# A four-layer sequence model on one core: a reordered start, a second mixer in pairs of tiles, separate row picks, and last experts woven in earlier

## The diff under test

The first sequence's start is ordered anew: dt and its softplus come before x and z, the mean square of the normalised rows is worked out from the variance on GpSimd instead of by four Square passes of ScalarE, the cumulated sums go to DRAM from two queues, and the head pairs begin at step 4 instead of 7. For the other sequences the start is spread over other steps. The second mixer takes its 4 tiles two at a step, and its gate is `tanh(x / 2) + 1` with the halves put into `half_d` and `drive_w` (the plus one on GpSimd). The row fetches are pieces of their own ("pick"); those of sequences 2 and 3 land in memory of block 2's weights, in buffers of their own, and the transposed input of the last experts moves there too (`hT_last`). The last experts of sequences 0 and 1 stand at steps 67 and 76 instead of 77 and 86, those of 2 and 3 at 89 and 98 instead of 95 and 104, among the picks and the second mixer of sequences 2 and 3.

```diff
-FIRST_PAIR = 7
+FIRST_PAIR = 4
...
         first = FIRST_PAIR + g * PAIRS
-        begin = first - FIRST_PAIR - (2 if g else 0)
-        for n, kind in enumerate(("stat", "xn", "norm0", "turn0", "zx", "soft", "sums")):
-            pieces.append((begin + n, (kind, g)))
+        begin = first - 9 if g else 0
+        for n, kinds in enumerate((("stat",), ("xn",), ("norm0",), ("turn0", "dt0", "soft", "x0", "sums", "z0"), ("xtok",))
+                                  if g == 0 else
+                                  (("stat",), ("xn",), ("norm0",), ("turn0",), ("dt0", "x0", "z0"), ("soft", "xtok"), ("sums",))):
+            pieces += [(begin + n + i / 10, (kind, g)) for i, kind in enumerate(kinds)]
...
-    within = ["silu1", "ff", "down", "blocks", "expert1", "out2", "turn", "route0", "route1", "rows1", "rank", "dt1", "in1", "out1",
-              "step1", "scan1", "sq", "seen", "norm", "slots", "scatter", "comb0", "add"]
+    within = ["silu1", "scan1", "ff", "down", "blocks", "expert1", "out2", "turn", "route0", "route1", "rows1", "rank", "step1", "dt1",
...
         unit(ROUTE0_AT[g], ("seen", "e", g), ("norm", "e", g), ("turn", "e", g), ("route0", g))
...
         unit(MIXER1_AT[g], ("seen", "n", g), ("norm", "n", g), ("turn", "n", g))
         for c in range(INNER):
-            unit(MIXER1_AT[g] + 3 + c, ("in1", g, c), ("silu1", g, c), ("dt1", g, c), ("step1", g, c), ("scan1", g, c))
-        unit(MIXER1_AT[g] + 3 + INNER + 4, ("out1", g), ("seen", "N", g), ("add", "N", g))
+            unit(MIXER1_AT[g] + 3 + c // 2 * 2, ("in1", g, c), ("silu1", g, c), ("dt1", g, c), ("step1", g, c), ("scan1", g, c))
...
-ROUTE0_AT, RANK_AT, BLOCKS_AT, COMB0_AT = [15, 24, 33, 42], [28, 46], [39, 54], [54, 55, 70, 71]
-MIXER1_AT, EXPERTS1_AT = [57, 61, 74, 78], [77, 86, 95, 104]
+ROUTE0_AT, RANK_AT, BLOCKS_AT, PICK_AT, COMB0_AT = [15, 24, 33, 42], [28, 46], [36, 53], [51, 52, 68, 69], [51, 52, 72, 74]
+MIXER1_AT, EXPERTS1_AT = [54, 59, 75, 82], [67, 76, 89, 98]
...
+        accs += [w_in[:, i * WIDE:(i + 1) * WIDE].rearrange("p (t n) -> p t n", t=TILES) for i in range(2)]
...
-        picked = wide_mem[:, 0:2 * WIDE].rearrange("p (t n d) -> p t n d", t=TILES, n=2)
+        picked = [mem.rearrange("p (t n d) -> p t n d", t=TILES, n=2) for mem in (
+            wide_mem[:, 0:2 * WIDE], wide_mem[:, 0:2 * WIDE], w_in[:, 2 * WIDE:4 * WIDE], w_in[:, 4 * WIDE:6 * WIDE])]
...
+        hT_last = [w_in[:, (6 + i) * WIDE:(7 + i) * WIDE].rearrange("p (k n) -> p k n", k=KD) for i in range(2)]
...
-            return hT_later[(TURN["turn", layer, g] - N_SEQ) % 3]
+            return hT_last[g % 2] if layer == "p" else hT_later[LATER_TURN["turn", layer, g] % 3]
...
+        def store_sums(e, g, chunks):
+            for t in range(TILES):
+                for r in chunks:
+                    e.dma_start(cum_rows[g, :, r, :, t, :], row_sums[g % 2][t * HEADS:(t + 1) * HEADS,
+                                                                        r * CHUNK:(r + 1) * CHUNK]
+                                ).then_inc(rows_out[g], 16)
...
                                              for k in range(KD)], slice(t * HEADS, (t + 1) * HEADS))
                     ins.then_inc(sig, 1)
-                    if g == 0:
+                elif kind in ("x0", "z0"):
+                    hT = hT0[g % 2]
+                    name, col = ("x", COL_X) if kind == "x0" else ("z", COL_Z)
+                    if g == 0 and kind == "x0":
                         e.wait_ge(load["zx"], 16)
-                    for name, col in (("z", COL_Z), ("x", COL_X)):
-                        for k in range(KD):
-                            psum, sig = take_bank(e, (name, g, k))
-                            product(psum, [(w_in0[:, j, col + k * P:col + (k + 1) * P], hT[:, j, :])
-                                           for j in range(KD)]).then_inc(sig, 1)
-                elif kind == "soft":
+                    for k in range(KD):
+                        psum, sig = take_bank(e, (name, g, k))
...
                 kind, g = piece[0], piece[-1]
-                if kind in ("xn", "sq"):
+                if kind == "sq":
                     st = stats_of(piece)
                     for t in range(TILES):
-                        if kind == "xn":
-                            e.wait_ge(xn_done, tile_of(g, t) + 1)
-                        elif t == 0:
+                        if t == 0:
...
-                    n = TURN[piece]
                     dst = hT0[g % 2] if kind == "turn0" else hT_of(piece[1], g)
                     scale = {"turn0": "norm1", "m": "norm2"}.get(kind if kind == "turn0" else piece[1])
-                    before = TURN_PIECE.get(n - 2 if n < N_SEQ + 2 else n - 3)
-                    if n == N_SEQ + 2:
+                    if kind == "turn0":
+                        if g >= 2:
+                            wait_written(e, *end_of_hT(("turn0", g - 2)))
+                    elif piece[1] == "p":
+                        if g == 0:
+                            e.wait_ge(added, TILES * (ADD["add", "E", 1] + 1))
+                            for i in range(2):
+                                e.wait_ge(sorted_out[2 + i], 16 * len(range(i, BLOCK_PAIRS, 2)))
+                        if g >= 2:
+                            wait_read(e, *end_of_hT(("turn", "p", g - 2)))
+                    elif LATER_TURN[piece] < 2:
+                        wait_written(e, *end_of_hT(("turn0", LATER_TURN[piece] + N_SEQ - 2)))
+                    elif LATER_TURN[piece] == 2:
...
+                    if g == 0:
+                        wait_read(e, "cums", g)
+                        store_sums(e, g, (1,))
...
-                    e.activation(gated1[n % 8], psum[:, :], ACT.Sigmoid).then_inc(free, 1)
+                    e.activation(gated1[n % 8], psum[:, :], ACT.Tanh, scale=0.5).then_inc(free, 1)
...
                     e.activation(dk[n % 3], dt1[n % 3], ACT.Exp, scale=neg_a[:, c:c + 1]).then_inc(decays1, 1)
                 elif kind == "route1":
                     psum, free = wait_written(e, "route1", g)
-                    if g == 0:
-                        e.wait_ge(added, TILES * (ADD["add", "E", LAST] + 1))
                     e.activation(route[g][:, :, 4, :],
                                  psum[:, 0:TILES * EXPERTS].rearrange("p (t e) -> p t e", t=TILES),
-                                 ACT.Sigmoid).then_inc(free, 1)
...
                     for t in range(TILES):
+                        if kind == "norm0":
+                            e.wait_ge(xn_done, tile_of(g, t) + 1)
...
                 elif kind == "comb0":
-                    r, y = route[g], accs[g % 2]
+                    r, y = route[g], accs[g]
                     for t in range(TILES):
-                        e.wait_ge(rows_picked[t], 32 * (g + 1))
-                        after(e.tensor_scalar(y[:, t, :], picked[:, t, 0, :], r[:, t, 4, 3:4], None, ALU.mult))
-                        e.scalar_tensor_tensor(out=y[:, t, :], in0=picked[:, t, 1, :], scalar=r[:, t, 4, 4:5],
+                        e.wait_ge(rows_picked[g % 2 * TILES + t], 32 * (g // 2 + 1))
+                        after(e.tensor_scalar(y[:, t, :], picked[g][:, t, 0, :], r[:, t, 4, 3:4], None, ALU.mult))
+                        e.scalar_tensor_tensor(out=y[:, t, :], in0=picked[g][:, t, 1, :], scalar=r[:, t, 4, 4:5],
                                                in1=y[:, t, :], op0=ALU.mult, op1=ALU.add).then_inc(combined, 1)
...
                     e.wait_ge(scan1, n + 1)
-                    e.scalar_tensor_tensor(out=xc[n % 5], in0=xc[n % 5], scalar=param("d1", c), in1=dt1[n % 3],
+                    e.scalar_tensor_tensor(out=xc[n % 5], in0=xc[n % 5], scalar=half_d[:, c:c + 1], in1=dt1[n % 3],
                                            op0=ALU.mult, op1=ALU.add).then_inc(y1, 1)
...
-                    src, scale = (7, 1.0) if piece in VAR else (10, 1.0 / D)
-                    if piece in VAR:
-                        e.wait_ge(var_done, VAR[piece] + 1)
+                    if kind == "xn":
+                        first = stats_of(("stat", g))
+                        e.wait_ge(root_done, ROOT["stat", g] + 1)
+                        e.tensor_tensor(st[:, :, 10], first[:, :, 7], first[:, :, 8], ALU.mult).then_inc(mean_square, 1)
+                        e.wait_ge(mean_square, 2 * g + 1)
+                        e.tensor_tensor(st[:, :, 11], st[:, :, 10], first[:, :, 8], ALU.mult).then_inc(mean_square, 1)
+                        e.wait_ge(mean_square, 2 * g + 2)
+                        e.tensor_scalar(st[:, :, 9], st[:, :, 11], 1.0, EPS, ALU.mult, ALU.add).then_inc(root_half, 1)
...
                                 ap=sort[a]["index"][:, n * HT + t:n * HT + t + 1], axis=0), rows, None
                                 ).then_inc(scattered[a], 16)
-                elif kind == "comb0":
+                elif kind == "pick":
                     a = g // 2
                     if g % 2 == 0:
```

(86 more changed lines are left out.)

12 lines of the change are left out of this document (10 added, 2 removed).

## The computation

```python
# block 1: state-space mixer, then a gated feed-forward
h = rmsnorm(u, norm1_w); zxbcdt = h @ in_proj_w.T          # z 256, x 256, B and C 32 heads x 64, dt 32
xBC = causal_conv1d(xBC, conv_w, conv_b)                   # 4 taps
cum = cumsum(-softplus(dt)) by chunk; scores = tril(exp(cum_i - cum_j)) * (C_i . B_j)
y = scores @ x + exp(cum) * C . (state before the chunk) + D * x
h = (y * silu(z + z_bias)) @ out_proj_w.T + u
block1 = h + (silu(r @ gate_w.T) * (r @ up_w.T)) @ down_w.T,  r = rmsnorm(h, norm2_w)
# block 2: 8 experts, the top 2 of each token, weights by softmax
top2(x @ w_router); y_e = square(relu(x @ w_fc[e])) @ w_proj[e]; block2 = sum of 2 weighted y_e
# block 3: second mixer, 512 inner channels
X = silu(conv(x @ in_proj_w.T)); gate = sigmoid(x @ gate_proj_w.T)
dt = softplus(X . dt_w + dt_b); s = scan(exp(-dt * exp(A_log)), dt * B * X)
block3 = ((C * s + D * X) * gate) @ out_proj_w.T
# block 4: 8 experts (bf16 products), the top 2 by sigmoid(x @ gate.T) + bias, and a shared one
h = silu(xb @ w1e.T) * (xb @ w3e.T); block4 = sum of 2 (h @ w2e.T) + shared(x)
```

## Where the time went without the edit

| what | value |
|---|---|
| time, median of 3 runs | 1260.09 us (1258.54 to 1260.68) |
| the profiled execution's own time, and its span | 1260.73 us, 1258.8 us |
| busy over the span: TensorE, VectorE, ScalarE, GpSimd | 1024.3, 720.8, 508.9, 408.2 us |
| TensorE busy in 0 to 60 us, and its clock by 15 us slice | 33.8 us; 1.00, 1.00, 0.89, 0.84 |
| TensorE busy in 60 to 740 us | 628.8 of 680 us, clock 0.97 |
| TensorE and ScalarE busy in 860 to 900 us | 33.62 and 37.54 of 40 us, clock 1.00 |
| TensorE busy in 900 to 930, 930 to 960, 960 to 990 us | 10.19, 9.21, 9.02 of 30 us each; clock 0.70, 0.62, 0.60 |
| TensorE and ScalarE busy in 1020 to 1050 us | 24.18 and 27.98 of 30 us, clock 0.94 |
| TensorE busy in 1120 to 1160, 1160 to 1200 us | 33.60, 37.72 of 40 us; clock 0.72, 0.71 |

### Its profile

The page is one execution under the profiler, slowest core; times in us unless marked ns, Lnnn a source line. Parts: engine busy times, 40 slices in busy tenths (PEclk is TensorE's granted clock), DMA queues, the critical chain, the costliest instruction groups (busy, mean ns, idle before and its releaser), DMA issues.

```text
span 1258.8 us, 20928 instructions
## 1 busy us (share of the span) xinstructions
PE 1024.3 (81%) x8076; PEld 614.0 (49%) x8076; DVE 720.8 (57%) x1486; ACT 508.9 (40%) x859; POOL 408.2 (32%) x467
## 2 busy tenths in 40 slices
PE   4798998989899998899998786598612686689985
PEld 2455555555455665566565575465312332353342
DVE  1587888779877987223442431444645446747653
ACT  3354544555364444123121232169910579512120
POOL 1437072625443463001224106511256202311111
PEclk9899999999999998899999888799866788777776
DMA  7201024111202240300001355220011000000000
GB/s 277 73 28 44 24 65 141 42 45 48 56 27 49 58 135 22 144 1 1 1 18 49 110 138 182 78 80 27 21 33 34 0 0 1 0 1 17 17 17 17
DMA packets 52529, 66.70 MB, mean 53 GB/s; under 512 B 16976, under 2 KB 38096, under 8 KB 51792
## 3 DMA queue, kind: packets, MB, share of 16 engines
q1 hardware_dynamic: 48928, 55.40, 14.1%
q0 software_dynamic: 3504, 9.97, 2.8%
HBM read 49.22 MB, written 15.60 MB: 51 GB/s over the span
## 4 chain that ended last, share of the span: by engine, by line
PE 47%; DVE 17%; issue 12%; POOL 8%; ACT 5%; DMA 4%; SPq 4%; DVEq 0%; POOLq 0%; ACTq 0%
PE bank L412 28%; PE dots_mem L412 4%; PE bank L631 4%; DVE area L959 3%; PE dots_mem L574 3%; DVE stats L967 2%; POOL wide L1355 2%; SPq L1438 2%; DVE rowB L959 2%; PE bank L425 2%; PE dots_mem L489 2%; PE bank L495 1%; POOL X L1378 1%; PE bank L507 1%; DMA quad_mem<-cum_rows 1%
## 5 line engine op out<-in xcount | busy, mean ns | idle before, releaser
L412 PE MATMUL bank<-hT,w_in 128*128 128x512 f32 x576 | 269.8, 615 | 8.2 <-DVE rowB L959 7.2
L959 DVE SCALAR_TENSOR_TENSOR area<-bank,params,area 128x511 f32<-128x511 f32 (+2 forms) x213 | 158.2, 743 | 38.7 <-ACT area L724 38.0
L412 PEld LDWEIGHTS bank<-hT,w_in 128*128 128x128 f32 x576 | 107.7, 196 | 125.2 <-issue 112.6
L959 DVE SCALAR_TENSOR_TENSOR rowB<-bank,params,rowB 128x511 f32<-128x511 f32 (+2 forms) x192 | 142.3, 741 | 42.8 <-ACT rowB L724 42.4
L1292 POOL TENSOR_TENSOR area<-area,consts 128x512 f32<-128x512 f32 x64 | 82.2, 1284 | 182.2 <-DMA area<-cum_rows 182.1
L1282 POOL TENSOR_SCALAR stats<-stats 128x4 f32<-128x4 f32 x40 | 8.7, 217 | 366.8 <-DVE stats L971 303.4
L412 PE MATMUL bank<-hT,y_mem 128*128 128x512 f32 x192 | 94.7, 626 | 9.4 <-DVE down_mem L959 4.0
L631 PE MATMUL bank<-w_in,quad_mem 128*128 x368 | 95.8, 405 | 3.4 <-issue 1.7
L724 ACT ACTIVATE rowB<-bank,params 128x512 f32<-128x512 f32 x64 | 49.7, 776 | 101.3 <-PE bank L412 101.2
L631 PEld LDWEIGHTS bank<-w_in,quad_mem 128*128 128x128 f32 x368 | 69.9, 202 | 17.0 <-issue 8.2
L724 ACT ACTIVATE area<-bank,params 128x512 f32<-128x512 f32 x71 | 55.1, 776 | 55.1 <-PE bank L412 55.1
(11 more groups left out here) (206 smaller groups left out, 1876.0 us busy)
## 6 DMA issues: line engine op xcount, KB each, us to landing
area<-cum_rows SPq DMA_DIRECT2D x128, 128.0 KB, 3.1
quad_mem<-sorted_rows SPq DMA_DIRECT2D x22, 256.0 KB, 3.0
expert_rows<-quad_mem SPq DMA_DIRECT2D x22, 256.0 KB, 2.2
w_in<-in_w_in SPq DMA_DIRECT2D x9, 512.0 KB, 7.4
sorted_rows<-quad_mem SPq DMA_DIRECT2D x1, 2944.0 KB, 11.3
X<-in_x SPq DMA_DIRECT2D x4, 512.0 KB, 10.5
quad_mem<-cum_rows SPq DMA_DIRECT2D x16, 128.0 KB, 3.4
y_mem<-quad_mem SPq DMA_DIRECT2D x128, 16.0 KB, 1.9
```

The costliest lines, as they stand in the source:

```text
L412: ins = e.matmul(psum[:, cols], lhsT, rhs, start=(i == 0), stop=(i == len(pairs) - 1))
L959: ins = e.scalar_tensor_tensor(out=dst[:, s:SEQ], in0=banks[b][:, 0:SEQ - s], scalar=w(TAPS - 1 - s), in1=dst[:, s:SEQ], op0=ALU.mult, op1 ...
```

## Forecast, written ahead of the run

The prediction took TensorE to bound 60 to 740 us and ScalarE the second mixer; 10 us at the start, 30 in the mixer and 53 of filled waits made 93 us less, about 1165 us, between 1120 and 1215.

## Measured

Change in run time: -4.4%.

The changed kernel takes 1204.11 us (median of four runs, 1200.56 to 1211.55) against 1260.12 us: 0.956 of the time before (95% interval 0.953 to 0.958), 56 us less. The profiled execution is the longest of the four, 1211.55 us, at a mean granted clock of 0.892 where the other three had 0.898 to 0.902.

What follows compares the result with a forecast made beforehand.

Steps and rivals of the forecast that it cites:

- The start, forecast 10 us: Start of the kernel: dt first gives about 9 us, Square passes and shorter stores perhaps 2 more, taken as 10 us.
- those 10.3 us: Start: dt is in SBUF at 21.81 us, its softplus begins at 32.12; dt first removes this wait but one load.
- From 60 to 740 us next to nothing: From 60 to 740 us TensorE is busy for 628.8 of 680 us, so next to no gain was expected.
- The second mixer, forecast 30 us: Second mixer, bound by ScalarE: fewer table loads over 8 pairs save 31 to 41 us, 30 of it on the path.
- The gap, forecast 53 us: After the first two sequences: last experts of sequences 0 and 1 fill TensorE's waits of 31.0 and 22.3 us, 53 us.
- The clock: In the filled gap the clock, 0.60 to 0.70 there, should stay higher; no time was given for it.
- The way to slower: 18 interleaved expert pieces each cost two more table loads (46 us), waits only move: about 1266 us; chance of slower 0.05.

## Review

### Why the prediction was right in direction and too large in size

The forecast added 10 us at the start, 30 us in the second mixer and 53 us of filled waits to 93 us less, about 1165 us. The kernel came to 1204.1 us, 56 us less: faster, as forecast, with each of the two larger terms giving some 59% of what was forecast.

The main cause of the gain is the new step numbers of the second half (the combination and second mixer of sequences 2 and 3, and all last experts), which let the last experts of sequences 0 and 1 run in a stretch where TensorE had nothing to do: with the old step numbers put back the kernel took 1235.6 us instead of 1204.1, so they give 31.5 of the 56 us. The tanh gate gives 17.7 us (1221.8 us with Sigmoid back), the mean square without Square passes 9 to 11 us (1214.8 us with them back), the order of the first start 2.9 us (1207.0 us with the old one). Taken back one at a time they sum to 61 to 63 us, somewhat more than the 56 us: the parts overlap, or the difference is within the intervals, 3 to 5 us on either side of each, or parts that were not put back cost something; the 2.9 us by themselves are not clear of them.

- **The start, forecast 10 us, came out at 12.7 us by the first feed-forward, but from another source, so that the sum came near is luck.** The forecast read the first mask's wait for the sums as the bound and gave the order of dt and softplus 9 us, the Square passes and shorter stores 2. The mask did come 14.5 us earlier, 11.5 us of it lost again with the old order; but the old order cost only 2.9 us, since TensorE fills that time with products that it must make anyway, and the Square passes were worth 9 to 11. The step that failed is "the first mask waits for the sums, so those 10.3 us fall away": a wait at GpSimd was priced as if it were TensorE's.
- **"From 60 to 740 us next to nothing" failed too.** The four Square passes of each sequence stood in ScalarE's list among the head pairs and held up the copy that TensorE waits for: in the first 450 us 13.5 us in 6 waits before, 1.9 us in 3 after, 12.1 us in 5 with the Square passes back. TensorE's busy share, 628.8 of 680 us, hid that some of the 51 us between could be had.
- **The second mixer, forecast 30 us, gave 17.7 us.** The size of ScalarE's saving was about right: 82 loads to 56 in the whole kernel, 26 x 1.283 = 33.4 us, forecast 31 to 41 (in the mixer's own lines 49 to 27, 28.2 us). The mis-sized step was the share of it on the path: 30 us forecast, 17.7 measured. It was read from one stretch of the kernel before, 860 to 900 us, where ScalarE was busy for 37.54 of 40 us, but TensorE already for 33.62. That half of the mixer gave least. With the tanh gate alone the kernel before took 1246.2 us, 25.7 us of loads removed and 16.4 us won; by the two traces sequences 0 and 1, in whose stretch that reading lies, gave 4.4 us and sequences 2 and 3, with as many tiles, 9.9 (there TensorE was busy for 24.18 of 30 us beside ScalarE's 27.98). With Sigmoid put back into the changed kernel the first two lost 2.7 us and the other two 8.1 by the traces; TensorE is the fuller engine of that stretch there with either gate (36.71 of 40 us with Sigmoid, 37.78 with tanh). That the next engine, standing 4 us in 40 behind the first, sets the limit fits all of this, but no run changed TensorE's load alone. The Trainium skill ("ScalarE: Activation LUTs", "What ACT_TABLE_LOAD costs") gives a load as 1283 ns, which the trace has to the nanosecond, and a switch with its drain as about 2.66 us, which it does not show: from the end of one ACTIVATE to the start of the next across a load pass 1.30 us (868.52 to 869.82).
- **The gap, forecast 53 us, gave 31.5 us.** The forecast counted the two longest waits of TensorE ahead of the second mixer of sequences 2 and 3 (31.0 and 22.3 us) as filled. Only one was: after the change TensorE still stands for 21.7 us, 904.8 to 926.5. With the old steps put back the two waits are 20.8 and 29.7 us, 50.5 in all, so 28.8 us of waiting went, near the 31.5 measured. The new pieces could not start where the first wait lies: sequence 0's mixer ends before it, at 896 us, but its residual add and norm lie in GpSimd's and VectorE's lists behind the scans and gates of sequence 1's second mixer, the last of which is itself ready only at 925.7 us.
- **The clock did not rise in the gap**, where the forecast hoped for it: 0.66 from 895 to 985 us, 0.64 from 900 to 990 us before. In the tail it was no higher either: 0.65 from 1110 us to the end in the changed kernel's trace and 0.75 over the same work in the trace with the old start order (from 1111 us), against 0.74 before (from 1112 us).
- **The way to slower, expert pieces that bring table loads between exp and ln, did not come**: 56 loads in the whole kernel, fewer than before. And GpSimd's 32 picks, each issued by itself in about 1.26 us, do not explain what is missing: with one plain DMA in place of each eight, which leaves out the gather, the kernel took 1194.4 us, 9.7 us less, not the 20 to 35 us that the chain of waits suggested.

What of the 31.5 us is due to the experts and what to the second mixer's and the combination's own steps was not separated; they were put back together. No run put back the earlier steps of block 2 and of the first two sequences' second mixer, the tiles in pairs, the separate picks with their buffers, or the spread start of sequences 1 to 3 and the two store queues, so what these give or cost is open.

### What to carry to other kernels

When one engine is nearly full and the next is at 85%, expect less than the whole of a saving on the first: here some 34 us of ScalarE work gave 18, and least where the next engine was fullest. Read that stretch by stretch, not from one. To fill a wait with other work, ask first what that work itself waits for; a filler whose inputs stand in the other engines' lists behind the same wait cannot start in it. A small pass in the list of an engine that has time to spare still costs when another engine waits for what stands behind it: read the waits by pairs, not the busy share.

### What the runs showed of the hardware

A tanh behind a silu starts with no load between them (silu, tanh, silu, tanh from 869.82 to 872.01 us behind one load), where Sigmoid behind silu took a load of 1.28 us each of 16 times. It does not hold the other way round: the router's tanh, coming first behind other functions, took a load at 929.16 us and the silu behind it another at 938.64. An explicit preload is carried out even when its table is already in place (16 loads for 16 tiles, where 8 pairs would do). A fetch of 1 MB as one plain DMA issued by GpSimd takes 0.96 us of it, where the same as eight indirect ones takes some 10 us (8 x 1.26).
